# Routing of each batch inside the attention, in place of a routing stage before each mixture of experts

### What does this kernel compute?

```python
x = x + attn0(layernorm(x))      # 16 heads of 8, low-rank K and V, causal
x = x + ffn0(layernorm(x))       # top 1 of 8 experts, at most 768 tokens each, gelu
n = layernorm(x)
x = x + n + attn1(n)             # 16 heads, q and k of 8, v of 64
x = x + ffn1(layernorm(x))       # top 2 of 8 experts, no limit on tokens, relu
# ffn: logits = xt @ Wr (+ br); expert(s) = the largest logit(s); gate = softmax
#      a token's place in its expert = how many earlier tokens chose that expert
#      y = gate * (act(x W1[e] + b1[e]) W2[e] + b2[e])
```

### Which lines change?

A class Router does the routing of one batch in steps that are put into both attentions, one batch behind the attention's own output: its three TensorE jobs (RX transposes, RL logits, RK ranks) become AUX jobs, and its other steps follow at set places in each engine's program. The prefix over tiles becomes a running count per batch. The reciprocal root is computed as exp(-0.5 ln) with one Newton step. In the second layer expert e gets the fixed region of 4096 rows from 4096 e on, so that a slot needs only the running count; a table `base`, computed after the last batch, says where each of the 39 tiles reads its rows. The larger buffer takes 44 zero fills of 520 KB in place of 20; they are issued by ScalarE, one per head pair, where SyncE had issued them. The blocks of roots and of routing ahead of the mixtures go.

```diff
+class Router:
+    def step(self, dve, instruction):            # each step waits for the one before
+        instruction.then_inc(self.st, 1)
+        self.n += 1
+        dve.wait_ge(self.st, self.n)
+    def root_act(self, act, b, stat):
...
+        act.activation(self.R0[:, :], self.MV[:, of, 1], ACT.Ln, bias=self.C["eps"][:, 0:1]).then_inc(self.root, 1)
+        act.wait_ge(self.root, 2 * b + 1)
+        act.activation(self.R0[:, :], self.R0[:, :], ACT.Exp, scale=-0.5).then_inc(self.root, 1)
+    def norm_dve(self, dve, b):
...
+        for t in range(TT):
+            tile = b * TT + t
+            dve.tensor_scalar(self.XN[:, t, 0:D], self.X[:, tile, :], self.MV[:, tile, 0:1],
+                              self.RSTD[:, tile:tile + 1], ALU.subtract, ALU.mult).then_inc(self.ln, 1)
+    def rows_pe(self, pe, b, AX1):
+        pe.wait_ge(self.ln, TT * (b + 1))
+        for t in range(TT):
+            i = pe.transpose(AX1[:, t * P:(t + 1) * P], self.XN[:, t, 0:D], self.C["identf"][:, :])
+    def logits_pe(self, pe, b, AX1):
...
+        for t in range(TT):
+            i = pe.matmul(AX1[:, t * E:(t + 1) * E], self.XT[:, t * P:(t + 1) * P], self.WR[:, :],
+                          start=True, stop=True)
+    def choose_dve(self, dve, b, AX1, aux_free, k):    # on [128, 4, 8]: 9 instructions, 17 in layer 1
...
+        for j in range(self.TOP):
+            self.step(dve, dve.tensor_reduce(self.TOPV[:, j, :], src, AX.X, ALU.max))
+            self.step(dve, dve.tensor_tensor(TM1, src, self.over_e(self.TOPV[:, j, :]), ALU.is_equal))
...
+        dve.tensor_tensor(self.CUM[:, b + 1, :], self.CUM[:, b, :], self.SUM[:, :], ALU.add).then_inc(self.chosen, 1)
+    def ranks_pe(self, pe, b, AX1):
...
+        pe.wait_ge(self.chosen, b + 1)
+        pe.matmul(AX1[:, 0:TT * E], self.TRI[:, :], ohb, start=True, stop=False)
+        for d in range(1, TT):
+            pe.matmul(AX1[:, d * E:TT * E], self.ONE[:, :], ohb[:, 0:(TT - d) * E], start=False, stop=False)
+        for t in range(TT):
+            i = pe.matmul(AX1[:, t * E:(t + 1) * E], self.ONE[:, :], self.CUM[:, b, :], start=False, stop=(t == TT - 1))
+    def slots_dve(self, dve, b, AX1, aux_free, k):     # 11 instructions, 10 in layer 1
...
+    def scatter_pool(self, pool, b, j):
+        turn = b * self.TOP + j
+        if j == 0:
+            pool.wait_ge(self.slotted, b + 1)
+            pool.wait_ge(self.ln, TT * (b + 1))
+        if turn >= 1:
+            pool.wait_ge(self.scat, 16 * TT * turn)
+        pool.iota(self.XN[:, :, D:D + 1].bitcast(mybir.dt.int32).rearrange("p t a -> p (t a)"),
+                  pattern=[[P, TT]], base=j * B * T + b * T, channel_multiplier=1).then_inc(self.marked, 1)
+        pool.tensor_copy(self.XN[:, :, D + 1:ROW].rearrange("p t a -> p (t a)"),
+                         self.GATE[:, j, :]).then_inc(self.marked, 1)
+        pool.wait_ge(self.marked, 2 * turn + 2)
+        for t in range(TT):
+            pool.indirect_dma_start(self.xbuf, bass.IndirectOffsetOnAxis(ap=self.SLOT[:, j, b * TT + t:b * TT + t + 1],
+                                                                         axis=0),
+                                    self.XN[:, t, :], None).then_inc(self.scat, 16)
@@ attention0
-           (5, 2, "OT1", 0), (6, 1, "MT0", 1), (7, 2, "OT2", 0)]
+           (5, 1, "RX", -1), (5, 2, "OT1", 0), (6, 0, "RL", -1),
+           (6, 1, "MT0", 1), (7, 0, "RK", -1), (7, 2, "OT2", 0)]
-                def fill(first, n):                   # on SyncE, three per batch
+                def fill(s):                          # on ScalarE, one per head pair
...
+                    act.dma_start(to, C["zero"][:, k, :, 0:to.shape[2]]).then_inc(C["zeroed"][k], 16)
+                        if p == 7 and 0 <= time - 1 < B:
+                            R.scatter_pool(pool, time - 1, 0)
+                            if (p, v) == (4, 2) and 0 <= time - 1 < B:
+                                R.norm_dve(dve, time - 1)
@@ attention1
+           (7, 0, "RX", -1), (0, 0, "RL", -2), (1, 2, "RK", -2)]
+    TIMES = range(-2, B + 2)
+                        if p in (2, 3) and 0 <= time - 2 < B:
+                            R.scatter_pool(pool, time - 2, p - 2)
+                            if (p, v) == (5, 2) and 0 <= time - 1 < B:
+                                R.norm_dve(dve, time - 1)
+                        if b == B - 1:
+                            R.tiles_dve(dve)          # owner and base of the 39 tiles
@@ moe
-        with routing:                                 # the whole routing block
...
                     def rows(j, m):
+                        if layer == 1:
+                            j = sp.value_load(C["base"][0:1, j:j + 1] ...)
                     for j in range(DEPTH):
                         weights(j, j)
-                    sp.wait_ge(scat, 16 * NT * TOP)
                     for j in range(DEPTH):
                         rows(j, j)
-                        for t in range(NT):
-                            pool.indirect_dma_start(
-                                xbuf, bass.IndirectOffsetOnAxis(ap=SLOT[:, k, t:t + 1], axis=0),
-                                XN[:, t, :], None).then_inc(scat, 16)
@@ program
-        rstd("ffn0", False)
-        rstd("ffn1", False)
```

More of the change, by code:

```diff
@@ L131, in attention0, with zeros_before @@
         stat = sem("stat")
+        zero_marked = sem("zero_marked")
+        def zeros_before(e):
+            return 4 * (e // 2) + (len(C["fills"][0]) if e % 2 else 0)
         LANDED = 16 * 5
@@ L173, in restack @@
                                          part).then_inc(stacked, 16)
-                def fill(first, n):
[L176 to L179, removed]
                 for time in TIMES:
@@ L199, in _, with mark_zeros @@
                 pool.memset(V[:], 1.0).then_inc(cleared, 1)
+                R.constants(pool)
+                def mark_zeros(e):
+                    if e >= 2:
+                        pool.wait_ge(C["zeroed"][e % 2], 16 * zeros_before(e))
+                    elif e == 1:
+                        pool.wait_ge(C["zeroed"][1], 16 * len(C["fills"][0]))
+                    pool.iota(C["zero"][:, e % 2, :, D:D + 1].bitcast(mybir.dt.int32).rearrange("p c a -> p (c a)"),
+                              pattern=[[1, ZERO_ROWS // P]], base=NOWHERE + ZERO_ROWS * (e + 1),
+                              channel_multiplier=ZERO_ROWS // P).then_inc(zero_marked, 1)
                 def low_parts(b):
@@ L237, in _ @@
                             select(s)
+                        e = (PAIRS * time + p - 10) // 4
+                        if p % 4 == 2 and 0 <= e < E:
+                            mark_zeros(e)
+                        if p == 7 and 0 <= time - 1 < B:
+                            R.scatter_pool(pool, time - 1, 0)
+                for k in range(2):
+                    pool.wait_ge(C["zeroed"][k], 16 * zeros_before(E + k))
+                pool.wait_ge(R.scat, 16 * NT)
             @block.vector
@@ L294, in evacuate @@
                                           .broadcast_to([P, TT, 4, DV]), ALU.mult).then_inc(aux_free, 1)
+                    elif name == "RL":
+                        dve.wait_ge(aux_full, k + 1)
+                        R.choose_dve(dve, b, AX1, aux_free, k)
+                    elif name == "RK":
+                        dve.wait_ge(aux_full, k + 1)
+                        R.slots_dve(dve, b, AX1, aux_free, k)
                     elif name == "OUT":
@@ L377, in _ @@
                                                              act_func_set_id=EXP_AND_LN))
+                def fill(s):
+                    first, later = C["fills"]
+                    if s < 0:
+                        return
+                    if s < len(first):
+                        if s == 0:
+                            act.wait_ge(C["zero_set"], 2)
+                        to, k = first[s], 1
+                    elif s < len(first) + 4 * E:
+                        e = (s - len(first)) // 4
+                        if s % 4 == 0:
+                            act.wait_ge(zero_marked, e + 1)
+                        to, k = later[e][s % 4], e % 2
+                    else:
+                        return
+                    act.dma_start(to, C["zero"][:, k, :, 0:to.shape[2]]).then_inc(C["zeroed"][k], 16)
                 for time in TIMES:
                     for p in range(PAIRS):
+                        fill(PAIRS * time + p)
                         for v in range(UNITS):
@@ L387, in _ @@
                                 middle_parts(time + 2)
+                            if (p, v) == (4, 1) and 0 <= time - 1 < B:
+                                R.root_act(act, time - 1, stat)
+                            if (p, v) == (6, 2) and 0 <= time - 1 < B:
+                                R.weigh_act(act, time - 1)
                             for name, b in aux_at(time, p, v):
@@ L483, in aux @@
```

(60 more changed lines are left out.)

484 lines of the change are left out of this document (220 added, 264 removed), and 2 rows, old and new, of the table AUX.

### What does the profiler show before the change?

How to read it: one execution, slowest core, us unless ns; L and a number is a source line. 1 busy time by engine, 2 the same in 40 slices (tenths; PEclk the granted TensorE clock), 3 DMA queues, 4 the chain that set the end, 5 groups by cost and what they waited for, 6 DMA issues and landing times. The chain is left out here.

```text
span 1782.9 us, 24615 instructions
## 1 busy us (share of the span) xinstructions
PE 1336.1 (75%) x8250; PEld 602.9 (34%) x8250; DVE 927.1 (52%) x1537; ACT 787.3 (44%) x1491; POOL 808.1 (45%) x854
## 2 busy tenths in 40 slices
PE   3588888988706951499999999999999950059891
PEld 1233433433505840122222222222222240058881
DVE  4466666665321225476867676767766233012223
ACT  1266666667202421166565656565656510024330
POOL 3133333333054430057676656576666704744441
PEclk9999989999557985599999999999999955579996
DMA  2332222230033742122221212121210103137665
GB/s 69 78 89 81 85 86 76 64 84 21 1 113 110 203 123 61 29 67 57 48 61 44 69 39 67 47 61 44 64 41 26 38 13 107 51 89 202 192 194 153
DMA packets 143405, 140.32 MB, mean 79 GB/s; under 512 B 23074, under 2 KB 117730, under 8 KB 140227
## 3 DMA queue, kind: packets, MB, share of 16 engines
q1 hardware_dynamic: 123522, 118.01, 24.9%
q0 software_dynamic: 7104, 14.66, 2.4%
q10 hardware_dynamic: 12672, 6.29, 1.3%
HBM read 97.65 MB, written 40.47 MB: 77 GB/s over the span
## 5 line engine op out<-in xcount | busy, mean ns | idle before, releaser
L834 DVE TENSOR_REDUCE A_neg_max<-A_work 128x2 f32<-128x1024 f32 x256 | 309.9, 1218 | 173.5 <-PE A_work L1016 173.0
L775 POOL TENSOR_TENSOR A_prob_sums<-A_probs 128x1024 f32<-128x1024 f32 x128 | 303.0, 2367 | 174.8 <-ACT A_probs L930 174.4
L930 ACT ACTIVATE A_probs<-A_scores 128x512 f32<-128x512 f32 x512 | 277.7, 596 | 177.7 <-PE A_scores L1005 173.9
L1030 PE MATMUL A_o<-A_probs,A_v 128*64 128x512 f32 x1024 | 279.3, 625 | 1.9 <-ACT A_ctxT L937 1.9
L1537 ACT ACTIVATE F_hT<-F_hp,F_w 128x256 f32<-128x256 f32 x252 | 105.5, 471 | 298.7 <-PE F_hp L1505 297.5
L332 ACT ACTIVATE A_probs<-A_scores 128x512 f32<-128x512 f32 (+1 forms) x384 | 179.6, 521 | 93.1 <-PE A_scores L403 93.0
L1597 POOL DMA_INDIRECT results<-F_ys,F_xs x126 | 121.6, 965 | 161.6 <-DVE F_ys L1560 141.0
L1494 PE MATMUL F_tp<-identf,F_xs 128*128 128x128 f32 x126 | 27.2, 302 | 170.9 <-DMA F_xs<-x_slots 170.6
L1016 PE MATMUL A_work<-k_stack,q_stack 48*128 48x512 bf16 x512 | 105.0, 395 | 44.4 <-DMA k_stack<-qk_scratch 32.1
L257 DVE TENSOR_REDUCE A_neg_max<-A_work 128x8 f32<-128x1024 f32 x64 | 78.4, 1225 | 113.8 <-PE A_work L421 112.6
L1505 PE MATMUL F_hp<-F_xsT,F_w 128*128 128x256 f32 x504 | 124.2, 391 | 0.0
(11 more groups left out here) (209 smaller groups left out, 2042.9 us busy)
## 6 DMA issues: line engine op xcount, KB each, us to landing
A_recip<-A_recips SPq DMA_DIRECT2D x64, 256.0 KB, 3.9
F_w<-in_L_ffn_w SPq DMA_DIRECT2D x63, 258.0 KB
F_w<-in_L_ffn_w SPq DMA_DIRECT2D x63, 256.0 KB
qk_scratch<-A_qk_parts SPq DMA_DIRECT2D x64, 192.0 KB, 3.2
x_slots<-zero SPq DMA_DIRECT2D x16, 520.0 KB, 3.6
F_xs<-x_slots SPq DMA_DIRECT2D x63, 130.0 KB
q_stack<-qk_scratch SPq DMA_DIRECT2D x32, 192.0 KB
k_stack<-qk_scratch SPq DMA_DIRECT2D x32, 192.0 KB
```

The source lines that it names most:

```text
L775: pool.tensor_tensor(PS[:, s % 3, c], PT[:, n % RING], PT[:, n % RING + 1], ALU.add)\
L834: dve.tensor_reduce(M[:, g % 2, v, 2 * i:2 * i + 2], WORK[:, m % 2], AX.X, ALU.max, negate=True).then_inc(w_free, 1)
L930: act.activation(PT[:, n % RING, half, :], S[:, half, :], ACT.Exp, scale=scale).then_inc(exp_done, 1)
L1030: i = pe.matmul(O[DV * half:DV * half + DV, :], V[:, kt, at:at + DV], PT[:, n % RING, half, :], start=(kt == 0), stop=(kt == TT - 1))
```

### How long did it take before?

| | |
|---|---|
| median of 3 runs | 1787.09 us (1780.89 to 1789.41) |
| profiled execution | 1784.97 us, span 1782.9 us |
| first attention, 60 to 446 us | 386.0 us, PE busy 332.5, DVE 249.3, ACT 240.3, POOL 120.3 us |
| roots, routing and scatter, 470 to 548 us | 78.0 us, PE busy 20.7, DVE 20.4, POOL 31.4 us |
| tiles of the first mixture, 548 to 700 us | 152.0 us, PE busy 99.6 us, granted clock 0.83 |
| second attention, 700 to 1445 us | 745.0 us, PE busy 677.9, DVE 490.7, ACT 406.2, POOL 448.5 us |
| roots, routing and scatter, 1445 to 1576 us | 131.0 us, PE busy 20.7, DVE 27.2, POOL 63.8 us |
| tiles of the second mixture, 1576 to 1760 us | 184.0 us, PE busy 154.3 us, granted clock 0.95 |

### What was expected?

The prediction took exposed routing in the two gaps as the time to save and TensorE, busy 86% and 91% in the attentions, as the limit there: 1787 - 132 + 75 = 1730 us, range 1685 to 1785.

### Did it help?

Change in run time: +0.68%.

The changed kernel takes 1793.06 us (median, 1784.47 to 1802.94) where the kernel before, run on the same chips, takes 1780.89 us: ratio 1.0068, 95% interval 1.0038 to 1.0098. It is slower by 0.7%.

The account below looks back on a forecast made before the run.

Parts of the forecast that it names:

- the gaps: Stretches without attention or tile, from last statistics to the first tile's transpose: 84.6 us in the first layer, 133.0 in the second.
- The gaps shrink by 132 us, to 38 and 48: Between attention and first tile of each layer: only the last batch's routing stays exposed, saving 47 and 85 us.
- The seven batches cost 6 us each in the first attention and 5 in the second, 75 us in all: Inside both attentions: routing of seven of eight batches delays TensorE, adding 40 and 35 us.
- The first term: First attention: routing inside it costs 6 us a batch, or 40 us; the second attention's term is 35 us.
- VectorE's steps are 7 to 11 us a batch, choice, ranks and slots at about 0.2 us a step: Routing on VectorE: 7 to 11 us added per batch; choice, ranks and slots are 20 to 30 dependent steps.
- TensorE's own new jobs, 2 us a batch: Routing jobs on TensorE inside the attentions: some 2 us added per batch.
- The strongest way to the slow side, two thirds of 290 us reaching TensorE: Both attentions: added engine time reaches TensorE through shared bank and in-order queues, 195 us, ending at 1850 us.

### Why was the prediction wrong?

The prediction was 1730 us and faster; measured were 1793 us, slower by 0.7% (1.0068, interval 1.0038 to 1.0098).

The main cause: routing that overlapped nothing before now stands in the instruction order of GpSimd and VectorE ahead of short operations that TensorE waits for, and the seven batches cost the attentions 144 us, more than the 127 us that the gaps give back. In both attentions together TensorE is idle 81 us longer and busy 63 us longer, and only some 30 of the 63 are its new jobs. The scatters are the largest part. Without the scatters of those batches the kernel took 1721.9 us (0.9702), and without VectorE's choice and slot steps as well 1701.7 us (0.9552). Together they account for 5.2% of the time, about 92 us.

- *The gaps shrink by 132 us, to 38 and 48.* Right: they shrank by 44.2 + 82.5 = 126.7 us, to 40.5 and 50.6. In the first layer the weight issue lasts 12.9 us, from 542.90 to the end at 555.81, and the first tile starts 18.1 us after the issue began, where 17 were forecast. (The forecast's 20 to 30 steps of 0.2 us are 4 to 6 us, not its 5 to 7; that changes little.)
- *The seven batches cost 6 us each in the first attention and 5 in the second, 75 us in all.* This step failed. Measured were 55.8 and 88.3 us, 144 together; the second batch, from the last statistics of the batch before it to its own, grew from 48.8 to 57.4 us and from 86.8 to 97.7. The first term was too low by 16 us, the second by 53. The prediction named the right mechanism, in-order engines with TensorE behind them, but its 6 and 5 us had no row behind them: it did not follow what would stand behind each scatter and each choice, and who waits for that.
- *What the scatters cost.* 84 scatters of 1.28 us stand in those batches, 107 us of GpSimd; left out, they shorten the kernel by 65 us. In the first attention they delay the splitting of the maxima, in the second the normalisation that a projection waits for. Moved behind these, they cost the first attention almost nothing (last statistics at 494.9 us against 520.5; 491.6 without them). In the second the same move only shifted the stall, and the kernel took 1784.1 us (1.0012). With two row buffers and the scatters in twos it took 1750.1 us (0.9808), and the second attention was still 28.6 us longer than with the scatters left out.
- *VectorE's steps are 7 to 11 us a batch, choice, ranks and slots at about 0.2 us a step.* The amount was near: VectorE's busy time grew by 53 and 84 us, 7.6 and 12.0 a batch. But a step is that short only where GpSimd is quiet. The 0.17 us on which the forecast rested had been read in a stretch in which GpSimd ran nothing beside them. In the second attention some of the steps meet GpSimd's instructions of 2.4 and 1.3 us. Groups of VectorE there, in the kernel after (count, busy, mean ns, idle before):

```profile
L174 DVE TENSOR_TENSOR A_onehot<-A_w,A_pick 128x32 f32<-128x32 f32 x14 | 15.8, 1128 | 0.5
L244 DVE TENSOR_TENSOR A_slot<-A_rank,A_pick 128x4 uint32<-128x4 f32 x14 | 9.6, 686 | 0.5
L183 DVE TENSOR_TENSOR A_expd<-A_top 128x4 f32<-128x4 f32 x7 | 7.1, 1015 | 0.2
...
L177 DVE SCALAR_TENSOR_TENSOR A_tm<-A_onehot,A_logits 128x32 f32<-128x32 f32 x7 | 1.3, 192 | 0.2
```

  The step of the first line lasts 0.19 us when it runs alone and 2.37 us when it meets an addition of GpSimd; 1.13 is the mean of both. With GpSimd's instructions around the choice cut to 16 columns, VectorE's unchanged, the choice fell from 6.7 to 3.6 us and the kernel to 1765.6 us (0.9881). Cut into pieces and spread over the batch instead, the steps met more of GpSimd, and the kernel with the scatters moved went from 1784.1 to 1810.8 us (1.0175).
- *TensorE's own new jobs, 2 us a batch.* About right: some 15 us in each attention. Without scatters, choice and slots, but with all of TensorE's jobs, the second attention is 773.0 us long, 8.5 above the kernel before (the first 504.4, which is 39.7 above). Not priced at all was what follows a wait: the granted clock over the second attention fell from 0.93 to 0.90, and 29 of the 38 us that busy PE gained there are the same instructions running slower.
- *The strongest way to the slow side, two thirds of 290 us reaching TensorE.* Half did (144 of 290). The chance of 0.07 given to a slower kernel was too small, with a term in the sum that had no row behind it.

Still open: of the first attention's 56 us the scatters explain some 29. With the scatters left out TensorE is busy there 18 us longer than in the kernel before, some 15 of them with its new jobs, and idle 9 us longer; it waits about 2 us in each of six batches for VectorE's row maxima behind the routing. Leaving out choice and slots there as well ended that wait but brought a longer one for a DMA, so what VectorE's steps cost the first attention stays open. The 44 zero fills of 520 KB, 20 in the kernel before, were in every run of the new routing; no run shows what they cost. A choice placed where GpSimd is idle, together with the two buffers, was not tried.

### What carries over to other kernels?

Idle time of an engine is room only between the instructions that others wait for: before work is moved into a pipelined stage, write down for each engine what would stand directly behind it in program order, and who waits for that. Price VectorE's small two-input steps from a stretch in which GpSimd is as busy as it will be beside them, not from a quiet one. A wait on TensorE should be counted with the slower matmuls that follow it; and long queue entries such as scatters belong behind the short operations of their slot, few at a time: that, with a second row buffer, took this change from 1.0068 to 0.9808 of the time before.

### What did the runs show of the hardware?

With four scatters behind each of two normalisations, a two-input step of VectorE was held not for one GpSimd instruction but for four in a row: 8.95 us where 0.68 is usual, with its end 0.56 us after the last of them, and the same in four batches. The Trainium skill, page "SBUF — State Buffer", section "SBUF: two separate sides", says that the port pair which VectorE and GpSimd share is "an **exclusive lock**, not a bandwidth split", and that of a VectorE instruction with two SBUF inputs and a GpSimd instruction that reads SBUF whichever starts first keeps it for its whole length. The small steps of the routing's choice in the changed kernel agree with that: one began 0.04 us after GpSimd's addition and ended with it, 2.37 us instead of 0.19. The 8.95 us do not follow from the Trainium skill: that step began 0.22 us before the first of the four, while a scatter still ran, and yet it ended after all four. The measurement decides; what holds the step there was not isolated.

In the changed kernel TensorE, busy for nearly all of 15.7 us at a granted clock of 1.00, waited 3.77 us; 4.8 us at 0.50 followed, the lower of its two levels (1.2 GHz), in which a pair of matmuls took 2.08 us where it had taken 1.12. So the wait cost about 1.6 times its length (3.77 + 4.8 x 0.5 = 6.2 us, worked out from these rows), and the slow stretch shows in the profile as busy time.
